# A four-layer graph network with experts on 8 cores: an expert stream, a ring of tiles and counters for each group of graphs

## The chip, the cores and the metric

The program runs on all 8 NeuronCores of one Trainium2 chip. The cores do not talk to each other: each takes 8 of the 64 graphs and a full copy of the weights. A core has five engines with their own instruction queues: PE (TensorE, matmuls, with the weight load shown apart as PEld), DVE (VectorE), ACT (ScalarE), POOL (GpSimd) and SP (SyncE, which only issues DMAs here). Each queue runs strictly in the order in which the program was written, and semaphores tie the queues together. The metric is the device time, in microseconds (us), of the slowest of the 8 cores. The kernel before takes 606.55 us (median of 3 runs, 603.98 to 608.04).

## The reference

`x` has 64 graphs of 128 nodes and 128 features. Four layers follow; each adds a graph part and an expert part to `x`, both on a layer norm of `x`:

```
x = x + graph_part_n(layernorm(x), adj, ...)     n = 0..3
x = x + experts_n(layernorm(x), ...)

0: masked attention over the nodes       | 8 experts, hidden 512, relu,  top 2
1: two graph convolutions, then four     | 8 experts, hidden 128, gelu,  top 2
   LSTMs over windows of 1, 2, 3, 4 nodes|
2: attention over 256 edges              | 16 experts, hidden 256, relu, top 2, layer norm after
3: three-part neighbour sums ("hops"):   | 8 experts, hidden 256, gelu,  top 2
   diagonal, upper, lower part of adj    |
```

The kernel computes every expert for every token and multiplies by a weight that is zero for all but two experts:

```
for e in range(E):
    h = act(tokens @ w1[e] + b1[e])
    out = out + combine[:, e:e+1] * (h @ w2[e] + b2[e])
```

## The kernel before, in words

**Two groups.** The 8 graphs of a core are two groups of 4; a tile holds one group, 128 partitions by 512 columns of f32. Each group goes through the layers in turn: norm, graph part, norm, routing, experts (a "mixture"). What one group does has no data in common with the other, apart from the weights.

**A mixture** (class `Mixture`, L771) works in units, one for each 128 rows of an expert's hidden size: 32 units in layer 0, 8 in layer 1, 32 in layer 2, 16 in layer 3. A unit k goes through seven parts:

- `Up` (L882 to L884, PE): three 512-column matmuls, since tokens and weights are split into a high and a low half (high x high, low x high, high x low);
- `Hid` (L940, ACT): the activation out of PSUM, into the tile `hidden(k)`;
- `Spread` (L912, PE): once for each expert, its weight for every token over all partitions;
- `Scale` (L959, DVE): hidden times weight, in place;
- `High` (L977, ACT) and `Low` (L996, DVE for half of the units, POOL for the others): the two halves of the scaled tile;
- `Down` (L1040 to L1042, PE): three matmuls that add into the group's bank `down`.

`Tail` (L1065, L1072, L1078; L1082 to L1103 for layer 2) turns the result and adds it to x.

**What the mixtures share.** `hidden(k)` is one of 5 tiles of the group, free again when `Low` has read it. The two halves are in a ring of 5 pairs, `hid_high` and `hid_low`, that belongs to the whole core; a pair is free when `Down` has read it (`half_freed`). All counters (`up_ready`, `down_ready`, ...) belong to the core too, so the eight mixtures form one stream: group 0 of layer 0, group 1 of layer 0, group 0 of layer 1, and so on, and no part of a mixture may start before the same part of the mixture before (`former`) has ended.

**What sets the order.** All instructions are written in one list by a planner (`merged`): each stage gives its ticks a cost by engine, and the planner takes, again and again, the tick that could start first by those costs. `YIELD` and `DELAY` shift single rows of it. Each engine's queue is that list, cut to the engine. Stages beside the mixtures: `Norm` (L461 to L482), `Attention`, `Routing` (transposes L499, gates L650, weights out at L674), `Convolutions` (L1141 to L1192), `Lstm` (four of them, inputs L1271 and L1286, states L1297 and L1300), `AddHidden` (L1397), `Edges` (L1562 on, its last add is L1787), `Hops` (L1817, L1824).

**DMA.** SP loads the first weights at the start. The weights of layer 2 take the place of those of layer 0: SP waits for the last `Down` of group 1 in layer 0. Those of layer 3 take the LSTM's place and wait for group 1's last LSTM. `Split` (L415 ACT, L424 DVE and POOL) makes the high and low halves.

**Hops.** The three parts of `adj` are cut out on POOL (L1853, three instructions) in the first tick of group 0's `Hops`, into a table of the edges that is free by then.

## Time and profile before

| | us |
|---|---|
| median of 3 runs | 606.55 |
| the profiled execution, its slowest core, first to last instruction | 605.1 |
| the other cores of that execution | 590.6 to 604.8 |
| PE busy / DVE / ACT / POOL | 524.0 / 392.0 / 313.1 / 190.3 |

The profile gives no time of the profiled execution beside its span; the span lies 1.45 us under the median. "Busy" is the union of an engine's instructions; a matmul's end is modelled, so PE's busy time is not work at its peak. PEclk is the clock that TensorE was granted, as a share of full speed: its two levels are 1.00 (2.4 GHz) and 0.50 (1.2 GHz), and a stretch shows their mean.

### The profile page before, as it was taken

The numbers are of one execution on the slowest core, as the hardware profiler recorded it, in microseconds if no ns is written. First come the engines' busy times: TensorE is split into PE (matmuls) and PEld (weight loads), VectorE is DVE, ScalarE is ACT, GpSimd is POOL, SyncE is SP. The second block draws the span as 40 slices with busy tenths as digits, with TensorE's granted clock in tenths as the row PEclk, the third lists the DMA queues.
The fourth block names the chain that finished last, engine by engine and source line by source line (L and its number), as shares of the span: only waits on it lengthen the run. The fifth ranks groups of instructions, "written<-read, shape, count | busy, mean of one in ns | idle before, by whom it ended". The sixth has DMA issues, their size and how long they took to land.

```text
span 605.1 us, 9166 instructions; the slowest of 8 cores (590.6 to 605.1 us)
## 1 busy us (share of the span) xinstructions
PE 524.0 (87%) x2133; PEld 368.0 (61%) x2133; DVE 392.0 (65%) x988; ACT 313.1 (52%) x570; POOL 190.3 (31%) x173
## 2 busy tenths in 40 slices
PE   3537989999999988999796779999989999889896
PEld 2334656666777765756685555676655666656563
DVE  2887988887656654245735356665865777688764
ACT  0715676677555414253432156655664765654773
POOL 3431534345121210012320113431514454355342
PEclk9956899999999955567757678999996999879999
DMA  8910000000000250000001100000000000000000
GB/s 238 310 71 2 1 2 0 2 2 1 1 2 1 82 197 1 1 0 2 2 1 67 74 0 2 1 2 1 2 1 0 2 2 0 2 0 2 17 2 17
DMA packets 2788, 16.75 MB, mean 28 GB/s; under 512 B 305, under 2 KB 305, under 8 KB 1074
## 3 DMA queue, kind: packets, MB, share of 16 engines
q1 hardware_dynamic: 2738, 16.18, 8.3%
q8 instruction: 20, 0.33, 0.2%
q14 instruction: 30, 0.25, 0.1%
HBM read 15.65 MB, written 0.52 MB: 27 GB/s over the span
## 4 chain that ended last, share of the span: by engine, by line
PE 66%; DVE 15%; issue 9%; ACT 6%; DMA 1%; POOL 1%; DVEq 1%; POOLq 0%; ACTq 0%; SPq 0%
PE group_psum L1286 8%; PE group_psum L882 7%; PE down L1040 6%; PE down L1041 5%; PE down L1042 5%; PE group_psum L883 5%; PE group_psum L884 5%; PE group_psum L912 4%; PE group_psum L1271 3%; DVE group_work L959 3%; PE group_psum L1297 2%; DVE group_work L471 2%; ACT hid_high L977 1%; ACT group_work L940 1%; DVE hid_low L996 1%
## 5 line engine op out<-in xcount | busy, mean ns | idle before, releaser
L996 POOL TENSOR_TENSOR hid_low<-group_work,hid_high 128x512 fp32r<-128x512 f32 x88 | 118.8, 1351 | 266.6 <-ACT hid_high L977 225.6
L940 ACT ACTIVATE group_work<-group_psum,constants 128x512 f32<-128x512 f32 x176 | 118.6, 684 | 87.8 <-PE group_psum L884 81.0
L959 DVE TENSOR_TENSOR group_work<-group_work,group_psum 128x512 f32<-128x512 f32 x176 | 115.8, 681 | 63.1 <-PE group_psum L912 47.2
L977 ACT ACTIVATE hid_high<-group_work 128x512 fp32r<-128x512 f32 x176 | 106.3, 626 | 50.5 <-DVE group_work L959 39.9
L996 DVE TENSOR_TENSOR hid_low<-group_work,hid_high 128x512 fp32r<-128x512 f32 x88 | 66.8, 759 | 22.1 <-ACT hid_high L977 20.8
L1040 PE MATMUL down<-hid_high,big_high 128*128 128x512 f32 x128 | 57.1, 446 | 5.5 <-DVE hid_low L996 4.6
L882 PE MATMUL group_psum<-tokens_high,big_high 128*128 128x512 f32 x128 | 56.9, 445 | 3.3 <-ACT group_work L940 2.5
L1041 PE MATMUL down<-hid_low,big_high 128*128 128x512 f32 x128 | 51.9, 405 | 0.0
L1042 PE MATMUL down<-hid_high,big_low 128*128 128x512 f32 x128 | 51.8, 405 | 0.0
L884 PE MATMUL group_psum<-tokens_high,big_low 128*128 128x512 f32 x128 | 51.6, 403 | 0.0
L883 PE MATMUL group_psum<-tokens_low,big_high 128*128 128x512 f32 x128 | 51.3, 401 | 0.0
L912 PE MATMUL group_psum<-own_weights,selector 48*128 48x512 bf16 x80 | 32.5, 409 | 8.2 <-DVE group_work L959 7.8
L1338 ACT ACTIVATE group_work<-group_psum 128x256 f32<-128x256 f32 (+4 forms) x42 | 17.8, 451 | 36.7 <-PE group_psum L1300 21.4
L882 PEld LDWEIGHTS group_psum<-tokens_high,big_high 128*128 128x128 f32 x128 | 24.6, 192 | 19.4 <-issue 16.2
L1040 PEld LDWEIGHTS down<-hid_high,big_high 128*128 128x128 f32 x128 | 25.1, 196 | 18.0 <-issue 13.7
L424 POOL TENSOR_TENSOR big_low<-big_raw,big_high 128x512 fp32r<-128x512 f32 x16 | 21.1, 1330 | 30.1 <-ACT big_high L415 30.1
L1286 PE MATMUL group_psum<-tokens_high,mid_high 128*128 128x128 f32 (+3 forms) x72 | 30.3, 421 | 0.0
L912 PEld LDWEIGHTS group_psum<-own_weights,selector 48*128 48x128 bf16 x80 | 7.4, 94 | 37.6 <-issue 37.2
L1042 PEld LDWEIGHTS down<-hid_high,big_low 128*128 128x128 f32 x128 | 25.0, 195 | 6.1
L884 PEld LDWEIGHTS group_psum<-tokens_high,big_low 128*128 128x128 f32 x128 | 24.6, 192 | 5.9
L471 DVE TENSOR_SCALAR group_work<-x_all,group_means,group_rstd 128x128 f32<-128x128 f32 x64 | 26.1, 468 | 2.9 <-POOL group_rstd L482 2.8
L1041 PEld LDWEIGHTS down<-hid_low,big_high 128*128 128x128 f32 x128 | 25.2, 197 | 4.5 <-issue 0.5
(261 smaller groups left out, 1005.6 us busy)
## 6 DMA issues: line engine op xcount, KB each, us to landing
big_raw<-in_experts SPq DMA_DIRECT2D x8, 1024.0 KB, 13.3
mid_raw<-in_lstm SPq DMA_DIRECT2D x2, 1024.0 KB, 24.1
mid_raw<-in_experts SPq DMA_DIRECT2D x2, 1024.0 KB, 6.4
small_raw<-in_experts SPq DMA_DIRECT2D x1, 1024.0 KB, 27.0
constants<-in_constants SPq DMA_DIRECT2D x1, 972.5 KB, 7.9
x_all<-in_x SPq DMA_DIRECT2D x2, 256.0 KB, 11.5
out<-x_all SPq DMA_DIRECT2D x2, 256.0 KB, 2.0
constants<-in_constants SPq DMA_DIRECT2D x1, 487.5 KB, 5.8
```

Of the source, the lines that this page charges most:

```text
L882: pe.matmul(bank, w.high[:, mix.first(k)], high_x, start=True, stop=False)
L883: pe.matmul(bank, w.high[:, mix.first(k)], low_x, start=False, stop=False)
L884: pe.matmul(bank, w.low[:, mix.first(k)], high_x, start=False, stop=True).then_inc(mix.up_ready, 1)
L912: pe.matmul(mix.side.spread[:, :], chip.selector[:, e:e + 1].to_broadcast([3 * MOST, P]), chip.own_weights[mix.g][:, :], start=True, stop= ...
L940: act.activation(mix.hidden(k), mix.side.up[k % mix.UPS][:, :], mix.layer.act, bias=self.chip.const(f"b1_{mix.layer.n}")[:, k:k + 1]).then ...
L959: dve.tensor_tensor(mix.hidden(k), mix.hidden(k), mix.side.spread[:, :], ALU.mult).then_inc(mix.scaled_ready, 1)
L977: act.activation(mix.halves(k)[0], mix.hidden(k), ACT.Copy).then_inc(mix.high_ready, 1)
L996: return engine.tensor_tensor(low, mix.hidden(k), high.bitcast(F32), ALU.subtract)
L1040: pe.matmul(bank, w.high[:, mix.second(k)], high, start=False, stop=False)
L1041: pe.matmul(bank, w.high[:, mix.second(k)], low, start=False, stop=False)
L1042: pe.matmul(bank, w.low[:, mix.second(k)], high, start=False, stop=(k == mix.K - 1)).then_inc(mix.down_ready, 1)
L1286: mm = pe.matmul(self.by_window(self.gate(s, j)), self.weight(0, w_half, j), self.windows(x_half, s), start=False, stop=(s == 0 and n == 2 ...
```

## The change

- Each group gets counters of its own for its mixtures, and `former` is now the mixture of the same group one layer before. A mixture of one group no longer waits for one of the other group: their units may stand mixed in every queue.
- Each group gets 5 `hid_high` tiles of its own. `hid_low` of a group lies in the same memory as its 5 `hidden` tiles: `Low` writes where it reads. A tile is free for `Hid` of unit k only when `Down` of unit k-5 has read it; the separate wait for a free pair is gone.
- The parts of `adj` for the hops get a tile and a stage of their own (`HopParts`), which stands right behind the edge tables at the start.
- SP waits for the last `Down` of both groups before it loads layer 2, and for both groups' last LSTM before it loads layer 3.
- `YIELD` and `DELAY` have new numbers, and with the waits they give a new order of all instructions.

```
-        self.hid_high = [self.sb(f"hid_high{n}", [P, COLS], F32R) for n in range(Mixture.NH)]
-        self.hid_low = [self.sb(f"hid_low{n}", [P, COLS], F32R) for n in range(Mixture.NH)]
...
+            if n < Mixture.NS:
+                with chip.nc.sbuf_tensor(f"{tag}work{n}", [P, COLS], F32) as shared:
+                    self.work.append(shared)
+                self.low.append(self.sb(f"hid_low{n}", [P, COLS], F32R))
...
+        self.high = [self.sb(f"hid_high{n}", [P, COLS], F32R) for n in range(Mixture.NS)]
...
-        self.m = count_of(chip, "mixtures", 1)
+        self.m = count_of(side, "mixtures", 1)
...
-        self.up_ready, self.hid_ready = chip.sem("up_ready"), chip.sem("hid_ready")
+        self.up_ready, self.hid_ready = side.sem("up_ready"), side.sem("hid_ready")
...
-        u = (self.units + k) % self.NH
-        return self.chip.hid_high[u][:, :], self.chip.hid_low[u][:, :]
...
+        return self.side.high[k % self.NS][:, :], self.side.low[k % self.NS][:, :]
...
-            mix.wait_low(act, k - mix.NS)
+            act.wait_ge(mix.down_ready, mix.units + k - mix.NS + 1)
...
-        mix.wait_half_freed(act, k)
...
-                pe.wait_ge(*mix.earlier[mix.m - GROUPS])
+            if mix.former:
+                pe.wait_ge(*mix.former.done)
...
+class HopParts(Stage):
+    ticks = 1
+    COSTS = ("G.8",)
...
-DELAY = {"layer_one": 19.0, "tables": 0, "split2": 24.0, "split3": 64.0, "second": 14.0}
+DELAY = {"layer_one": 25.0, "tables": 2, "split2": 6.0, "split3": 64.0, "second": 16.0}
...
-                mixture = Mixture(chip, routings[-1], splits[layer.n], mixtures[-1] if mixtures else None)
+                mixture = Mixture(chip, routings[-1], splits[layer.n], mixtures[-GROUPS] if layer.n else None)
...
-                sp.wait_ge(second.down_ready, second.units + second.K)
+                for mixture in (first, second):
+                    sp.wait_ge(mixture.down_ready, mixture.units + mixture.K)
...
-                sp.wait_ge(*lstms[1].done)
+                for lstm in lstms:
+                    sp.wait_ge(*lstm.done)
```

The order, at three places of PE's queue. Line numbers are those of the file that the rows come from; a number behind a tile's name tells the group or the buffer (`tokens_high1`, `down1` and `group1_psum0` belong to group 1).

First place: PE, where group 0 begins its convolutions. Before, they stand among the units of group 1's first mixture (L1141 and L1151 are the convolutions; L1040 to L1042 and L882 to L884, with `down1` and `tokens_high1`, are group 1's Down and Up):

```order
L1141 MATMUL group0_psum0<-constants,group0_work6 128x128 x4
L1040 MATMUL down1<-hid_high2,big_high 128x512
L1041 MATMUL down1<-hid_low2,big_high 128x512
L1042 MATMUL down1<-hid_high2,big_low 128x512
L1040 MATMUL down1<-hid_high3,big_high 128x512
L1041 MATMUL down1<-hid_low3,big_high 128x512
L1042 MATMUL down1<-hid_high3,big_low 128x512
L1151 MATMUL group0_psum1<-group0_work0,constants 128x512
```

After (L1045 is the Tail of group 0's first mixture, L1121 to L1138 its convolutions, L1251 and L1266 its first LSTM; L544, L505 and L554 belong to the attention of group 1):

```order
L544 MATMUL group1_psum0<-group1_work1 128x128 x4
L505 MATMUL group1_psum2<-constants,group1_work1 128x128 x4
L1045 MATMUL down0<-constants,group0_work5 128x128 x4
L1121 MATMUL group0_psum0<-constants,group0_work6 128x128 x4
L1131 MATMUL group0_psum1<-group0_work0,constants 128x512
L505 MATMUL group1_psum1<-constants,group1_work5 128x128 x4
L1138 MATMUL group0_psum2<-constants,group0_work2 128x128 x4
L554 MATMUL group1_psum2<-group1_work2,group1_work0 128x128 x4
L1121 MATMUL group0_psum0<-constants,group0_work3 128x128 x4
L1251 MATMUL group0_psum0<-lstm_selector,lstm_bias_rows 128x512
L1266 MATMUL group0_psum0<-tokens_high0,mid_high 128x512
```

Group 1's attention has moved behind the last Down of group 0, and no unit of a mixture stands among these rows: the first Up of group 1 comes only inside group 0's second LSTM.

Second place: PE, where group 1 begins its second LSTM. Before, units of group 0's mixture of layer 1 stand around it (L882 to L884 with `small_high` and `tokens_high0`; L1271 and L1286 are the LSTM):

```order
L882 MATMUL group0_psum1<-tokens_high0,small_high 128x512
L883 MATMUL group0_psum1<-tokens_low0,small_high 128x512
L884 MATMUL group0_psum1<-tokens_high0,small_low 128x512
L1271 MATMUL group1_psum0<-lstm_selector,lstm_bias_rows 128x512
L1286 MATMUL group1_psum0<-tokens_high1,mid_high 128x256
L1286 MATMUL group1_psum0<-tokens_low1,mid_high 128x256
```

After (L1634, L1687, L1644 and L1652 are group 0's edge attention; L1251 and L1266 the LSTM):

```order
L1634 MATMUL group0_psum2<-group0_edge_running_t,edge_last_t 128x16 x2
L1687 MATMUL group0_psum0<-group0_edge_node,edge_ends_at 128x16 x2
L1644 MATMUL group0_psum1<-group0_edge_shifted,edge_src_t 128x16 x2
L1652 MATMUL group0_psum0<-group0_work2,edge_ends_at 128x512
L1251 MATMUL group1_psum0<-lstm_selector,lstm_bias_rows 128x512
L1266 MATMUL group1_psum0<-tokens_high1,mid_high 128x256
L1266 MATMUL group1_psum0<-tokens_low1,mid_high 128x256
```

Group 0's mixture of layer 1 is gone from here (it stands earlier now, among group 1's mixture of layer 0), and group 0's edge attention has come in its place.

Third place: PE, in the middle of group 1's edge attention. Before (L1640, L1646 and L1654 are the edge attention, the others units of group 0's mixture of layer 2):

```order
L1640 MATMUL group1_psum0<-constants,group1_edge_score 16x128 x2
L1040 MATMUL down0<-hid_high4,big_high 128x512
L1041 MATMUL down0<-hid_low4,big_high 128x512
L1042 MATMUL down0<-hid_high4,big_low 128x512
L912 MATMUL group0_psum2<-own_weights0,selector 128x512
L882 MATMUL group0_psum1<-tokens_high0,big_high 128x512
L883 MATMUL group0_psum1<-tokens_low0,big_high 128x512
L884 MATMUL group0_psum1<-tokens_high0,big_low 128x512
L1646 MATMUL group1_psum1<-constants,group1_work3 128x16 x2
```

After (L1634 to L1687 are the edge attention, L872 to L874 and L901 the units):

```order
L1634 MATMUL group1_psum2<-group1_edge_running_t,edge_last_t 128x16 x2
L872 MATMUL group0_psum1<-tokens_high0,big_high 128x512
L873 MATMUL group0_psum1<-tokens_low0,big_high 128x512
L874 MATMUL group0_psum1<-tokens_high0,big_low 128x512
L1687 MATMUL group1_psum0<-group1_edge_node,edge_ends_at 128x16 x2
L901 MATMUL group0_psum2<-own_weights0,selector 128x512
L1644 MATMUL group1_psum1<-group1_edge_shifted,edge_src_t 128x16 x2
L1652 MATMUL group1_psum0<-group1_work2,edge_ends_at 128x512
L1687 MATMUL group1_psum2<-group1_edge_node,edge_ends_at 128x16 x2
L1659 MATMUL group1_psum1<-group1_work2,edge_ends_at 128x512
```

Units stand more thinly here than before: 84 matmuls from the first to the last of this edge attention, 50 of them its own, where there were 128 with the same 50.

## Rows read from the trace of the kernel before

**Rows 1.** Page, part 2: PE's busy tenths and granted clock in 40 slices.

```profile
PE   3537989999999988999796779999989999889896
PEclk9956899999999955567757678999996999879999
```

**Rows 2.** Cores: span and mean granted clock of the fastest and slowest core.

```profile
core 5: 590.6 us, clock 0.898
core 6: 605.1 us, clock 0.858
```

**Rows 3.** Windows, slowest core: length, busy PE, PEld, DVE, ACT, POOL; PEclk, DMA share, GB/s.

```profile
0.00:49.00 49.00, 20.42 (x77) 16.34 (x77) 33.49 (x88) 14.48 (x31) 18.19 (x25) 0.81 0.62 191
49.00:65.00 16.00, 13.37 (x39) 8.18 (x39) 12.59 (x47) 10.90 (x23) 2.85 (x2) 0.72 0.01 2
65.00:123.30 58.30, 53.72 (x227) 36.39 (x227) 51.13 (x119) 40.29 (x79) 24.71 (x20) 1.00 0.00 1
123.30:205.30 82.00, 80.78 (x373) 58.70 (x371) 55.69 (x103) 50.05 (x93) 24.97 (x20) 1.00 0.00 1
205.30:329.00 123.70, 110.27 (x420) 81.79 (x420) 59.48 (x171) 41.49 (x85) 21.27 (x20) 0.62 0.11 35
329.00:389.00 60.00, 51.36 (x191) 34.24 (x192) 34.82 (x129) 27.41 (x44) 14.85 (x15) 0.75 0.10 36
389.00:424.00 35.00, 34.26 (x176) 25.63 (x175) 19.25 (x37) 20.40 (x34) 9.41 (x8) 1.00 0.00 1
424.00:451.00 27.00, 25.64 (x111) 18.07 (x109) 19.28 (x54) 18.17 (x31) 10.04 (x9) 1.00 0.00 1
451.00:527.50 76.50, 68.98 (x269) 46.70 (x268) 54.97 (x125) 45.70 (x77) 32.76 (x30) 0.91 0.00 1
527.50:573.90 46.40, 39.92 (x167) 26.27 (x165) 35.06 (x97) 26.81 (x45) 20.55 (x18) 0.93 0.02 6
573.90:602.70 28.80, 25.30 (x97) 15.66 (x96) 16.23 (x25) 17.44 (x30) 10.68 (x8) 1.00 0.00 1
```

**Rows 4.** Page, part 5: Up's second matmul; busy, mean ns of one, idle before.

```profile
L883 PE MATMUL group_psum<-tokens_low,big_high 128*128 128x512 f32 x128 | 51.3, 401 | 0.0
```

**Rows 5.** Timeline, PE: start, length; two neighbours at full clock, two at half.

```profile
142.33 0.39 PE L1042 MATMUL down<-hid_high,big_low 128*128 128x512 f32 x1
142.56 0.40 PE L882 MATMUL group_psum<-tokens_high,big_high 128*128 128x512 f32 x1
...
243.25 0.63 PE L882 MATMUL group_psum<-tokens_high,small_high 128*128 128x512 f32 x1
243.68 0.63 PE L883 MATMUL group_psum<-tokens_low,small_high 128*128 128x512 f32 x1
```

**Rows 6.** Timeline, group 0: Tail of layer 0, fourth LSTM's first matmul, sum behind it.

```profile
123.29 0.60 ACT L1072 ACTIVATE group_work<-down 128x512 f32<-128x512 f32 x1 [0.40 <-PE down L1042]
...
195.96 0.37 PE L1271 MATMUL group_psum<-lstm_selector,lstm_bias_rows 32*128 32x256 f32 x1
...
218.85 0.69 DVE L1397 TENSOR_TENSOR group_work<-tokens_high,tokens_low 128x512 f32<-128x512 f32 x1
```

**Rows 7.** Timeline, group 1: the same three places.

```profile
205.31 0.60 ACT L1072 ACTIVATE group_work<-down 128x512 f32<-128x512 f32 x1 [1.02 <-PE down L1042]
...
294.29 0.55 PE L1271 MATMUL group_psum<-lstm_selector,lstm_bias_rows 32*128 32x256 f32 x1 [0.32 <-issue]
...
328.84 0.69 DVE L1397 TENSOR_TENSOR group_work<-tokens_high,tokens_low 128x512 f32<-128x512 f32 x1
```

**Rows 8.** Waits: who waited for whom, us in total, times, longest.

```profile
PE down L301 <- DVE bias L322: 4.8, 1, 4.8
ACT hid_high L977 <- PE down L1042: 10.1, 7, 3.1
```

**Rows 9.** Lines: the hops' first matmuls, with what ended PE's idle time.

```profile
L1817 PE MATMUL group_psum<-edge_ends_at,group_work 128*128 128x384 f32 x16 | 6.0, 495 | 1.9 <-POOL edge_ends_at L1853 1.1 <-ACT group_work L1832 0.8
```

**Rows 10.** Page, part 6: weight loads, KB each, median us to landing.

```profile
big_raw<-in_experts SPq DMA_DIRECT2D x8, 1024.0 KB, 13.3
```

More of the change, by code:

```diff
@@ L900, in needs @@
             return [(mix.scale, e * mix.layer.HT - 1)]
-        former = [(mix.former.spread, mix.former.layer.E - 1)] if mix.former else []
-        return [(mix.routing, mix.routing.ticks - 1)] + former
+        return [(mix.routing, mix.routing.ticks - 1)]
     def pe(self, pe, e):
@@ L951, in needs @@
         mix = self.mix
-        former = [(mix.former.scale, mix.former.K - 1)] if mix.former and k == 0 else []
-        return [(mix.hid, k), (mix.spread, k // mix.layer.HT)] + former
+        return [(mix.hid, k), (mix.spread, k // mix.layer.HT)]
     def dve(self, dve, k):
@@ L969, in needs @@
         mix = self.mix
-        former = [(mix.former.high, mix.former.K - 1)] if mix.former and k == 0 else []
-        return [(mix.scale, k)] + mix.half_freed(k) + former
+        return [(mix.scale, k)]
     def act(self, act, k):
@@ L987, in needs @@
         mix = self.mix
-        former = [(mix.former.low, mix.former.K - 1)] if mix.former and k == 0 else []
-        return [(mix.high, k)] + mix.half_freed(k) + former
+        return [(mix.high, k)]
     def low_half(self, engine, k):
@@ L1845, in pool, with __init__ @@
     def pool(self, pool, t):
-        chip = self.chip
-        if t == 0 and self.earlier:
-            self.norm.wait_xn(pool)
-            for sem, value in self.earlier:
-                pool.wait_ge(sem, value)
-            for k, compare, sign in ((0, ALU.is_equal, 1), (1, ALU.is_gt, 1), (2, ALU.is_gt, -1)):
-                pool.affine_select(out=self.parts[:, k * P:(k + 1) * P], in_=chip.const("adj_t"), compare_op=compare,
-                                   fill=0.0, base=0, pattern=[[-sign, P]], channel_multiplier=sign)\
-                    .then_inc(self.parts_ready, 1)
-        if t == 1:
-            add_bias(pool, chip, self.norm, "hop_b", self.bias_added)
+        if t == 1:
+            add_bias(pool, self.chip, self.norm, "hop_b", self.bias_added)
+class HopParts(Stage):
+    ticks = 1
+    COSTS = ("G.8",)
+    def __init__(self, chip):
+        self.chip, self.ready = chip, chip.sem("hops_parts_ready")
+        chip.hop_parts = chip.sb("hop_parts", [P, 3 * P])
+    def pool(self, pool, t):
+        chip = self.chip
+        pool.wait_ge(chip.setup.constants_loaded, 16)
+        for k, compare, sign in ((0, ALU.is_equal, 1), (1, ALU.is_gt, 1), (2, ALU.is_gt, -1)):
+            pool.affine_select(out=chip.hop_parts[:, k * P:(k + 1) * P], in_=chip.const("adj_t"), compare_op=compare,
+                               fill=0.0, base=0, pattern=[[-sign, P]], channel_multiplier=sign)\
+                .then_inc(self.ready, 1)
 def ticks_of(*stages):
@@ L1900, in merged @@
             needs = stage.needs(t)
-            if row.at == 0 and row.after:
-                needs = needs + [row.after]
+            if row.at == 0:
+                needs = needs + row.after
             if all(tick in ended for tick in needs):
-                ready = max([row.clock] + [ended[tick] + (row.delay if tick == row.after else 0.0) for tick in needs])
+                ready = max([row.clock] + [ended[tick] + (row.delay if row.at == 0 and tick in row.after else 0.0) for tick in needs])
                 start = min([max(ready, free[engine]) for engine, _ in stage.costs(t) if engine.isupper()], default=ready)
@@ L1958, in program @@
                 else:
-                    stages = [Hops(side, norm, routings[3 * GROUPS - 1].done if g == 0 else None)]
+                    stages = [Hops(side, norm)]
                 routing_norm = Norm(side, g, [stages[-1].done])
                 routings.append(Routing(side, routing_norm, layer))
-                mixture = Mixture(chip, routings[-1], splits[layer.n], mixtures[-1] if mixtures else None)
+                mixture = Mixture(chip, routings[-1], splits[layer.n], mixtures[-GROUPS] if layer.n else None)
                 mixtures.append(mixture)
@@ L1976, in program @@
             Row([lstm_split, splits[1]], (first.up, 0), gap=1.5, yields=YIELD["splits"][1]),
-            Row([splits[2]], (second.down, second.K - 1), DELAY["split2"], gap=1.5, yields=YIELD["splits"][2]),
-            Row([splits[3]], (lstms[1], lstms[1].ticks - 1), DELAY["split3"], gap=1.5, yields=YIELD["splits"][3])])
+            Row([hop_parts], (tables, tables.ticks - 1)),
+            Row([splits[2]], [(mixture.down, mixture.K - 1) for mixture in (first, second)], DELAY["split2"], gap=1.5, yields=YIELD["splits"][2]),
+            Row([splits[3]], [(lstm, lstm.ticks - 1) for lstm in lstms], DELAY["split3"], gap=1.5, yields=YIELD["splits"][3])])
         with nc.Block() as block:
```

67 lines of the change are left out of this document (28 added, 39 removed).

## The prediction, made before the changed kernel ran

> **What bounds the kernel now.** I read the cores first: they end between 590.6 and 605.1 us, and the core that ends last has the lower granted clock [rows 2]. So the spread between cores is a spread of TensorE's clock, and the slowest core sets the metric. Next the page's slices: PE is busy in nearly all of them, but the clock is at full only up to about 205 us and again from 389 us; between them it falls to 0.5 to 0.7 [rows 1]. Busy time misleads here. A wide matmul is shown as 401 ns long [rows 4], yet at full clock its successor starts 0.23 us later, and at half clock 0.43 us later [rows 5]. The windows therefore matter more than the shares [rows 3]: 82 us hold 373 records at clock 1.00, and the 123.7 us behind them only 420 at clock 0.62. The long stretch is group 1's graph part of layer 1, from the Tail of its first mixture at 205.3 us to the sum behind its LSTMs at 328.8 us, 123.5 us [rows 7]; the same stretch of group 0, with units of group 1's mixture between its steps, took 95.6 us [rows 6]. Where the other group fills PE, a chain of small dependent steps costs less, since the clock stays up. Group 1's chain ends last. So the question is when group 1 finishes each step, and what stands beside it.
>
> **The change, stage by stage along group 1's chain.** I counted PE's matmul instructions in the two program orders between the same marks (the trace has some 4 to 12% more records than that for a stretch, so counts are compared with counts, and times come from the rows). The dense rate is 82.0 us for 359 instructions, 0.228 us each, and the densest stretch has 176 records in 35 us, 0.199 each [rows 3].
>
> - A, start to the last Down of group 0's first mixture. Before: it starts at 49.0 and ends at 123.3 us [rows 3, 6], 250 instructions in 74.2 us. Now 212, as most of group 1's attention has gone: 212 x 74.2/250 = 63 us. Layer 1's tables are set up later (DELAY's layer_one is 25 instead of 19), away from the bias row that PE waits for 4.8 us once [rows 8], of which I take 1.5 us. End at 49.0 - 1.5 + 63 = **110**; bounds 96 (212 at the dense rate of 0.228) and 122 (nothing saved but the 1.5 us).
> - B, from there to the first matmul of group 0's fourth LSTM, 204 instructions. Group 1's attention (16 of them), the convolutions and three LSTMs stand almost alone, with only the Ups of 10 units and the Downs of 5 of group 1's mixture late among them. The nearest rows are the same steps covered, 196.0 - 123.3 = 72.7 us [rows 6], and uncovered, 294.3 - 205.3 = 89.0 us [rows 7]. I take **80**: uncovered like the second, but without a whole mixture queued between its steps.
> - C, to the last Down of group 1's first mixture, 326 instructions, dense, with group 0's mixture of layer 1 mixed in: by 0.199 and 0.228 it is 65 to 74, I take **70**. This mark then falls at 260 us, where it was 205.3: 55 us are lost to group 1 here.
> - D, to the end of group 1's LSTMs. 321 instructions where 375 stood; group 0's edge attention has replaced its mixture. Before 123.7 us at clock 0.62, so 321 x 123.7/375 = **106**. Bounds 95.6 [rows 6] and 123.5 [rows 7].
> - E, to group 1's edge attention: 210 instead of 167, but now group 0's mixture of layer 2 fills it. By the dense rate 48, by the rate of before (60.0/167) 75. I take **56**, near the dense end, since the covered stretches of before ran at clock 1.00.
> - F, that edge attention: 84 instead of 128, its own 50 in a chain. By count 23, unchanged 35; **31**.
> - G, to the first Spread of group 1's mixture of layer 2: 46 instead of 111; by count 11, unchanged 27; **20**, since norm and routing are a chain.
> - H, that mixture: 242 instead of 244. Before 76.5 us at clock 0.91; at the dense rate 55; **66**.
> - I, to the first Spread of the last mixture: 125 instead of 147; by count 39.5, unchanged 46.4; PE was busy only 39.9 us of it, so the chain sets it: **46**.
> - J, the last mixture: 107 instead of 96, late Downs of group 0 among them; 28.8 x 107/96 = 32, I take **31** of 28.8 to 32; then 2.4 us to the span's end, as before (605.1 - 602.7).
>
> Sum: 110 + 80 + 70 + 106 + 56 + 31 + 20 + 66 + 46 + 31 + 2.4 = 618.4 us. The profiled span of before is 605.1, 1.45 us under the median, so the forecast is 618.4 + 1.5 = **620 us**, 2.2% over the 606.55. In the same ledger D to the end falls from 399.8 to 358.4 us, a gain of 41 us, which does not pay for the 55 us.
>
> **Edits that I cost at nothing.** Cutting the parts of adj early: POOL was waited for 1.1 us in the hops [rows 9], beside other mixtures' units; gone, the next wait there is ACT's 0.8. Three POOL instructions now stand at the start, where POOL is busy 18.2 of 49 us. The wait of High for a free pair, 10.1 us in 7 [rows 8], is gone, but Hid now waits for Down of five units before: five tiles for one unit's way through seven parts, as before. SP's load of layer 2 now waits for both groups' last Down and is released at 260 instead of 205 us: it takes 13.3 us to landing [rows 10], in 4 pieces behind each other, and ACT's first cast of it stands behind group 1's convolutions, some 15 us after the mark. If that cover is gone, ACT stands still at the cast, and group 1's LSTM behind it in ACT's queue, for the difference. SP's load of layer 3 still waits for group 1's LSTMs, which end last; nothing else is queued behind it on SP but the output.
>
> **Weighing a rule.** All 8 cores run this dense work, and the slowest core's clock reads 1.00 over 140 us on end, 65 to 205.3 [rows 3]. The Trainium skill's page "TensorE: Matmul & The Clock Gate" (Part 1: The HAM clock gate) says that dense matmuls on three cores of a die bring the die to 13/16 of its clock. By the trace the dense stages C, E, H and J stand as summed; what the rule would make of them is the fourth rival.
>
> **The rivals.**
> 1. *Faster: the clock stays up through both LSTM stretches.* Place: B and D. The deciding point is a granted clock of 0.8 or more in D. For it: group 0's stretch ran at 1.00 with a mixture beside it [rows 3, 6], and counts per time are not far off in E to H. Price: B 72.7 (-7), D 95.6 (-10), F 25 (-6), H 58 (-8): 620 - 31 = 589 us. Against: no unit stands between the steps of B's and D's LSTMs in the new order until late. 0.28.
> 2. *No change: half of that.* B 76, D 99, H 62: 620 - 15 = 605 us. For it: the gain of 41 and the loss of 55 us are of one size. 0.20.
> 3. *Slower still: the ring of its own is no ring.* A tile is free only after Down, so Hid stands in ACT's queue where both groups' work is queued behind it. The wait that it takes the place of was up to 3.1 us long and came 7 times [rows 8]; all seven at that length are 22 us, less what is hidden 20: 640 us. It decides once Hid's waits for Down sum above 10 us. Against: with 5 tiles PE was the slower part in the dense stretch, busy 80.8 of 82 [rows 3]. 0.10.
> 4. *The clock is limited where both groups' mixtures fill PE.* The nearest row is the mixture at 451 to 527.5 us, whose clock is 0.91 [rows 3]: dense stages of 70 + 56 + 66 + 31 = 223 us at 0.91 take 22 us more, 642 us. Every other dense window at 1.00 speaks against it [rows 3]. 0.02. By the figure of that page of the Trainium skill, 13/16, it would be an estimated 51 us, 671.
>
> **How the numbers follow.** The forecast has 0.40. Its bounds have half widths of 13, 8, 5, 14, 14, 6, 8, 11, 4 and 2 us (A to J); taken as independent and each as even between its bounds, eight in ten sums lie within 22 us, 598 to 642. With the rivals the range is 590 to 642: it leaves out about half of the first rival and of the third, and the fourth, together 0.2. One per cent, 6 us, is about what can be told from no change. Faster: nearly all of the first rival and a tenth of the forecast's spread, 0.30; within 1%: most of the second and a part of the forecast, 0.22; slower 0.48.
>
> **What would show it.** Each mark has its row in the changed kernel's trace: last Down of group 0's first mixture at 110, first matmul of its fourth LSTM at 190, last Down of group 1's first mixture at 260, end of its LSTMs at 366, its edge attention 422 to 453, its mixture of layer 2 from 473 to 539. The granted clock should be near 0.5 in about 112 to 165 and 265 to 335 and 1.00 in 190 to 260. The prediction is wrong if the mark at 260 comes before 245, or if D takes under 98 us; and the third rival is right if ACT waits at Hid for Down by more than 10 us in all.

## The result and the profile after

The changed kernel takes 617.05 us (median of 4 runs) against 606.22 us of the kernel before, run beside it. The highest run, 654.42 us, was a disturbed execution, with the cores of one die slower and at a lower clock; such runs, here and below, are in the medians and left out of the ratios. The ratio is 1.0167, 95% interval 1.0129 to 1.0205: slower, by about 11 us. The forecast was 620 us.

The profiled execution has a span of 613.2 us on its slowest core, where before had 605.1 [rows 2]. These are the cores of the changed kernel that end first and last, from the view of cores (span, mean granted clock):

```profile
core 4: 613.2 us, clock 0.848
...
core 6: 609.5 us, clock 0.853
```

The cores are closer to each other than before: 3.7 us between first and last instead of 14.5, and the fastest core lost more than the slowest. The two rows of PE in the page's 40 slices (busy tenths; granted clock in tenths), to be laid beside [rows 1]:

```profile
PE   2638999478999999878799999999868999978897
PEclk9967999665869999975575869999787999999789
```

Before, the clock was at full from slice 6 to 14 and then fell for long once, in slices 15 to 25, where group 1's LSTMs stand. Now it falls for long twice: in slices 8 to 12 (107 to 184 us), where group 0's convolutions and LSTMs stand almost alone, and in 18 to 24 (261 to 368 us), where group 1's do. The stages A to J of the prediction, as windows of the slowest core (length; busy us and count of PE, PEld, DVE, ACT, POOL; granted clock; DMA share; GB/s), answer to [rows 3]:

```profile
62.00:108.00 46.00, 44.28 (x181) 31.44 (x180) 37.75 (x63) 34.06 (x60) 21.65 (x17) 1.00 0.01 1
108.00:184.00 76.00, 60.50 (x229) 44.18 (x227) 38.09 (x119) 29.72 (x66) 10.27 (x9) 0.66 0.00 1
184.00:261.00 77.00, 71.68 (x331) 50.55 (x330) 55.36 (x130) 46.96 (x85) 26.57 (x22) 1.00 0.00 1
261.00:367.00 106.00, 94.30 (x383) 72.52 (x383) 51.08 (x136) 36.27 (x73) 18.48 (x17) 0.65 0.12 40
367.00:421.00 54.00, 52.60 (x217) 34.10 (x216) 41.82 (x107) 37.42 (x64) 22.36 (x18) 1.00 0.11 40
421.00:449.00 28.00, 25.17 (x127) 17.70 (x125) 14.29 (x26) 13.82 (x23) 5.76 (x5) 0.88 0.01 1
449.00:468.00 19.00, 13.99 (x52) 9.77 (x52) 12.37 (x55) 7.01 (x12) 6.72 (x8) 0.73 0.00 0
468.00:534.50 66.50, 64.08 (x263) 42.84 (x263) 47.89 (x111) 44.30 (x75) 30.75 (x25) 0.97 0.00 1
534.50:578.50 44.00, 36.55 (x147) 24.13 (x147) 29.30 (x88) 22.35 (x38) 13.38 (x14) 0.92 0.00 1
578.50:608.50 30.00, 28.36 (x102) 18.27 (x103) 18.46 (x28) 18.62 (x31) 13.71 (x10) 0.89 0.00 1
```

The loss arises in the second row. For 76 us PE has 229 records, about 3 a us, where the same steps of group 0 before had 321 records in 72.7 us at full clock, as this row of the kernel before shows (same columns):

```profile
123.30:196.00 72.70, 71.48 (x321) 51.33 (x319) 49.95 (x92) 45.11 (x82) 22.34 (x18) 1.00 0.00 1
```

The units that no longer stand in B stand in C, the third row. The mark that ends B and the next, from the timeline (start, length; the Tails of group 0's and group 1's first mixture, with group 0's fourth LSTM between them), answer to [rows 6, 7]:

```profile
108.02 0.60 ACT L1052 ACTIVATE group_work<-down 128x512 f32<-128x512 f32 x1 [2.05 <-PE down L1023]
...
184.10 0.34 PE L1251 MATMUL group_psum<-lstm_selector,lstm_bias_rows 32*128 32x256 f32 x1
...
261.32 0.60 ACT L1052 ACTIVATE group_work<-down 128x512 f32<-128x512 f32 x1 [2.59 <-PE down L1023]
```

Group 1's first mixture ends at 261 us, 56 us later than before; from there to the end it takes 352 us instead of 400. 48 us of the 56 come back: by the prediction's counts 1135 of PE's instructions stand behind that mark, where 1268 stood, since more of group 0's work is done by then.

### The profile page after: what moved, and what is told of

Same layout as the page of the kernel before. It is cut to its first block, busy times and chain, and to the rows that moved or that the text cites. A ratio compares the mean times of both kernels' runs of the same rounds, so it can differ in the third digit from the quotient of the medians.

```text
span 613.2 us, 8822 instructions; the slowest of 8 cores (609.5 to 613.2 us)
## 1 busy us (share of the span) xinstructions
PE 525.5 (86%) x2133; PEld 370.7 (60%) x2133; DVE 390.4 (64%) x988; ACT 313.8 (51%) x568; POOL 192.2 (31%) x173
## 4 chain that ended last, share of the span: by engine, by line
PE 68%; DVE 12%; issue 9%; ACT 7%; POOL 2%; DMA 1%; DVEq 0%; ACTq 0%; SPq 0%; POOLq 0%
PE group_psum L1266 8%; PE group_psum L872 7%; PE down L1021 7%; PE down L1022 5%; PE down L1023 5%; PE group_psum L874 5%; PE group_psum L873 5%; PE group_psum L901 3%; PE group_psum L1251 3%; ACT group_work L927 2%; PE group_psum L1277 2%; DVE group_work L945 2%; ACT group_hid_high L961 2%; PE group_psum L656 2%; PE group_psum L505 1%
## 5 line engine op out<-in xcount | busy, mean ns | idle before, releaser
L978 POOL TENSOR_TENSOR group_hid_low<-group_work,group_hid_high 128x512 fp32r<-128x512 f32 x88 | 119.4, 1361 | 247.2 <-ACT group_hid_high L961 247.2
L961 ACT ACTIVATE group_hid_high<-group_work 128x512 fp32r<-128x512 f32 x176 | 106.6, 626 | 47.0 <-DVE group_work L945 46.5
L978 DVE TENSOR_TENSOR group_hid_low<-group_work,group_hid_high 128x512 fp32r<-128x512 f32 x88 | 70.6, 804 | 14.1 <-ACT group_hid_high L961 13.9
L872 PE MATMUL group_psum<-tokens_high,big_high 128*128 128x512 f32 x128 | 59.1, 462 | 5.6 <-ACT group_work L927 4.2
L1021 PE MATMUL down<-group_hid_high,big_high 128*128 128x512 f32 x128 | 58.1, 454 | 4.8 <-POOL group_hid_low L978 2.4
L874 PE MATMUL group_psum<-tokens_high,big_low 128*128 128x512 f32 x128 | 53.3, 417 | 0.0
L1022 PE MATMUL down<-group_hid_low,big_high 128*128 128x512 f32 x128 | 53.2, 416 | 0.0
L1023 PE MATMUL down<-group_hid_high,big_low 128*128 128x512 f32 x128 | 52.9, 414 | 0.0
L872 PEld LDWEIGHTS group_psum<-tokens_high,big_high 128*128 128x128 f32 x128 | 25.6, 200 | 23.4 <-issue 20.1
L1021 PEld LDWEIGHTS down<-group_hid_high,big_high 128*128 128x128 f32 x128 | 25.6, 200 | 17.6 <-issue 13.4
L901 PE MATMUL group_psum<-own_weights,selector 48*128 48x512 bf16 x80 | 31.4, 399 | 3.3 <-DVE group_work L945 2.9
L1266 PE MATMUL group_psum<-tokens_high,mid_high 128*128 128x128 f32 (+3 forms) x72 | 31.6, 439 | 0.0
L874 PEld LDWEIGHTS group_psum<-tokens_high,big_low 128*128 128x128 f32 x128 | 25.9, 202 | 6.5
L1023 PEld LDWEIGHTS down<-group_hid_high,big_low 128*128 128x128 f32 x128 | 25.8, 201 | 6.3
L1022 PEld LDWEIGHTS down<-group_hid_low,big_high 128*128 128x128 f32 x128 | 25.9, 202 | 4.6 <-issue 0.5
L505 PE MATMUL group_psum<-constants,group_work 128*128 128x128 f32 x72 | 16.3, 349 | 14.3 <-DVE group_work L477 11.5
```

Source lines behind the costliest of these rows:

```text
L872: pe.matmul(bank, w.high[:, mix.first(k)], high_x, start=True, stop=False)
L874: pe.matmul(bank, w.low[:, mix.first(k)], high_x, start=False, stop=True).then_inc(mix.up_ready, 1)
L901: pe.matmul(mix.side.spread[:, :], chip.selector[:, e:e + 1].to_broadcast([3 * MOST, P]), chip.own_weights[mix.g][:, :], start=True, stop= ...
L961: act.activation(mix.halves(k)[0], mix.hidden(k), ACT.Copy).then_inc(mix.high_ready, 1)
L978: return engine.tensor_tensor(low, mix.hidden(k), high.bitcast(F32), ALU.subtract)
L1021: pe.matmul(bank, w.high[:, mix.second(k)], high, start=False, stop=False)
```

## The experiments

The theory: the loss is made by the order, and the tiles, counters and waits of the change cost nothing. The first rival: the structure costs it, above all the ring whose tile is free only after Down. The marks below are PE's first or last instruction of a stage on the slowest core; the prediction's rows end D later, at the sum behind the LSTMs [rows 6, 7].

### The new structure in the old order

The planner got its old numbers back, and rules that let no part of a mixture be planned before the same part of the mixture ahead of it in the old stream has ended. Tiles, waits, counters and early adjacency parts stay those of the changed kernel. (The two lines on YIELD and DELAY are in words.)

```
-YIELD, DELAY = the changed kernel's
+YIELD, DELAY = those of before
+            if mix.ahead:      # in the planner's needs of Up; likewise for the other parts
+                before.append((mix.ahead.up, mix.ahead.K - 1))
```

> The changed kernel's tiles, waits and early adjacency parts, but the list of instructions planned as before: old numbers, and no part of a mixture planned before the same part of the other group's mixture has ended. Theory (the order costs the time: group 1's first mixture ends at 261 instead of 205 us): that mark comes back to 203 to 210 us and the time to 600 to 609 us, no different from the kernel before. Rival (the structure costs it: a tile is free only after Down, for which ACT waits 28.3 us in the changed kernel): 612 us or more.

606.5 us, ratio to before 1.0001 (0.9977 to 1.0024). The windows of A to D (same columns as above):

```profile
48.30:118.60 70.30, 65.42 (x267) 45.50 (x268) 62.03 (x164) 52.71 (x104) 30.76 (x24) 0.94 0.00 1
118.60:199.00 80.40, 77.21 (x312) 54.92 (x311) 48.55 (x91) 43.71 (x79) 22.36 (x18) 0.87 0.00 1
199.00:212.00 13.00, 12.97 (x74) 10.45 (x75) 5.90 (x16) 5.50 (x12) 2.57 (x2) 1.00 0.01 2
212.00:327.50 115.50, 101.27 (x400) 75.47 (x399) 55.40 (x158) 40.40 (x82) 21.36 (x20) 0.67 0.11 37
```

B has 312 records, and the mark stands at 212 us, 2 us later than expected, with no effect on the time. So the loss goes when the order does, with the structure kept. Two limits stay. The list is near the old one but not the same: B took 80.4 us at clock 0.87 where it had 72.7 at 1.00, and C has 74 records where it had 54. And the early adjacency parts are in this run; alone they gain about 0.5% (below), so rings, counters and waits may cost about as much.

### The new numbers on the old structure

```
-YIELD, DELAY = those of before
+YIELD, DELAY = the changed kernel's        (all else as before)
```

> The kernel before with nothing changed but the planner's numbers, which are those of the changed kernel. By program order 8 matmuls of group 1's attention move behind group 0's first mixture, and group 1's first mixture ends 272 matmuls behind the start of group 0's fourth LSTM instead of 52. Theory (the order): slower than before, 610 to 622 us, the last Down of group 1's first mixture at 245 to 260 us. Rival (the structure): 603 to 609 us.

645.78 us, ratio 1.063 (1.0583 to 1.0678): slower, and by far more than expected. The mark is at 247 us, as expected, but a later stage is hit too. Stage G, between group 1's edge attention and its mixture of layer 2:

```profile
437.00:489.20 52.20, 44.28 (x162) 29.98 (x161) 31.36 (x72) 28.79 (x51) 21.04 (x17) 0.87 0.00 1
```

52 us, where the changed kernel has 19: in one stream group 1's mixture has to stand behind all that is left of group 0's. So with these numbers the new structure saves 29 us (645.78 against 617.05), and numbers and structure can't be judged one by one.

### Six tiles in the ring

The order is the changed kernel's to the instruction; Hid waits for Down of six units before. The sixth tile is the group's next work tile, with a sixth `hid_high` beside it (not shown).

```
-    NS, UPS = 5, 2
+    NS, UPS = 6, 2
...
-        if k >= mix.NS:
-            before.append((mix.down, k - mix.NS))
+        if k >= 5:
+            before.append((mix.down, k - 5))
```

> The changed kernel with six tiles in each group's ring instead of five, and the same order of instructions: Hid waits for Down of six units before. Theory (the order; the ring's waits are hidden behind PE's queue): ACT's waits for Down fall from 28.3 us to under 15 us and the time stays within 3 us of 617. Rival (the ring): the time falls by more than 6 us, to 610 or less.

623.39 us, ratio to before 1.0253 (1.0187 to 1.0318), against 1.0167 (1.0129 to 1.0205) for five tiles: no faster, rather slower by an amount that the intervals don't separate, and 6 us off the 617 that the theory expected within 3. ACT's waits at Hid (waited for; us in all, times, longest), first of the changed kernel, then of this one:

```profile
ACT group_work L927 <- PE group_psum L874: 58.8, 60, 6.0
...
ACT group_work L927 <- PE down L1023: 28.3, 30, 4.8
```

```profile
ACT group_work L929 <- PE group_psum L876: 67.6, 67, 5.5
...
ACT group_work L929 <- PE down L1025: 5.9, 2, 4.2
```

The wait for Down fell by 22 us, and ACT waited 9 us more for Up instead. Stage C kept its 77.1 us. The ring's wait is real, but taking most of it away did not shorten the kernel: the rival falls.

### Extra matmuls against the half clock

```
+def warm(pe, chip, g, psum, n):
...
+        for _ in range(n):
+            pe.matmul(by_graph(psum[:, :]), chip.ident_r[:, :], chip.ident_r[:, :].unsqueeze(1).to_broadcast([P, GB, P]),
+                      start=True, stop=True)
...
+            warm(pe, chip, g, self.projected0.psum, WARM_CONV[1])
             self.gathered.wait_taken(pe)
```

> The changed kernel with extra 512-column matmuls, whose results are overwritten by the matmul behind them, ahead of the waits of PE in both groups' convolutions (8, 6 and 8), ahead of the first LSTM (6) and ahead of each input step of the other LSTMs (2): 46 for each group, about 10 us of PE at full clock. Theory (stages B and D, 76 and 106 us, are long since PE runs at clock 0.65 there and is busy at it): the clock rises to 0.85 or more in B or D, D falls to 90 to 98 us and the time to 596 to 610 us. Rival (a chain of steps sets B and D, whatever the clock): both stages keep their length or grow by the extra matmuls, 617 to 632 us.

626.16 us, ratio to before 1.031 (1.0263 to 1.0357), so slower than the changed kernel. Stages B, C and D:

```profile
107.70:187.00 79.30, 66.99 (x268) 48.59 (x266) 38.29 (x119) 29.93 (x66) 9.28 (x10) 0.76 0.00 1
187.00:266.10 79.10, 73.79 (x338) 51.86 (x338) 55.25 (x130) 46.91 (x84) 26.68 (x23) 1.00 0.00 1
266.10:377.60 111.50, 101.23 (x427) 75.83 (x428) 51.06 (x136) 36.10 (x72) 18.38 (x17) 0.74 0.12 38
```

The clock rose from 0.66 to 0.76 in B and from 0.65 to 0.74 in D, and both stages grew, by 3 and 6 us. A higher clock, bought with work that stands ahead of the chain, was worth less than it cost. This run does not price the clock alone, since D holds 44 records more than in the changed kernel.

### The adjacency parts alone

```
+        hop_parts = HopParts(chip)
...
-                    stages = [Hops(side, norm, routings[3 * GROUPS - 1].done if g == 0 else None)]
+                    stages = [Hops(side, norm)]
```

> The kernel before with one part of the change alone: the parts of the adjacency are cut out at the start, in a tile of their own. Theory (this part is worth nothing: POOL was waited for 1.1 us in a stretch that other units fill): 604 to 609 us, a ratio within 0.5% of 1. Rival (the early POOL work delays the start, or the missing wait shortens the hops): 3 us or more either way.

602.86 us, ratio 0.9953 (0.9915 to 0.999): a gain of about half a per cent, 0.1 to 0.85 by the interval, at the edge of what can be told.

### Only the attention put back

```
+        order = attention_early(order, chains[1].ticks, mixtures[0])
```

The function takes group 1's 34 ticks of norm, attention and routing out of the changed kernel's list and puts each where the list of before has it, counted in ticks of group 0's first mixture.

> The changed kernel with group 1's first norm, attention and routing put back to where they stood before, between the units of group 0's first mixture; nothing else is moved, the first unit of group 1 still stands inside group 0's second LSTM. Theory 1 (the late attention alone is the loss): A grows by 8 to 12 us to about 118, B falls from 76 to 60 or less, the time falls to 605 to 612 us. Theory 2 (B has a floor of its own of about 72 us, the length of group 0's chain, so the loss is that group 1's units do not stand beside it): A grows by 8 to 12 us, B falls by 0 to 5 us, the time rises to 619 to 629 us.

633.32 us, ratio 1.0459 (1.0402 to 1.0516): 16 us slower than the changed kernel, 4 us beyond what theory 2 expected. A, B, C and D:

```profile
48.80:128.00 79.20, 68.20 (x253) 46.59 (x253) 60.06 (x152) 45.76 (x88) 27.52 (x24) 0.88 0.00 1
128.00:202.60 74.60, 56.15 (x190) 39.13 (x190) 29.00 (x70) 26.02 (x53) 7.55 (x6) 0.63 0.00 1
202.60:279.70 77.10, 71.80 (x330) 50.49 (x330) 55.29 (x130) 46.84 (x84) 26.66 (x23) 1.00 0.00 1
279.70:381.60 101.90, 89.94 (x382) 68.71 (x382) 51.20 (x136) 36.08 (x72) 18.59 (x17) 0.68 0.12 42
```

B lost 39 records and only 1.6 us. Group 0's chain takes about as long with much beside it as with little: 73 us with units beside it before, 75 to 76 almost alone. Group 1's attention was put beside it for nothing by the change, which was the cheap place for it; moved back into A it costs 19 us there, where 8 to 12 were expected. That the change should have put group 1's units there as well is argued so far, not shown; the next run tries it.

### The first mixture put back too

```
+        order = units_early(order, chains[1].ticks, chains[2].ticks, mixtures[0], mixtures[1])
```

Here group 1's first mixture moves as well, to where the kernel of the next section has it; the rest of the list is the changed kernel's.

> The changed kernel with group 1's attention, routing and first mixture moved to where the run a_numbers4 has them (278, 272 and 85 matmuls in A, B and C); all else keeps the changed kernel's order, so group 1's convolutions still stand behind group 0's mixture of layer 1. Theory 1 (the mark at the end of group 1's first mixture is what the time follows): the mark falls from 261 to 205 to 215 us and the time to 565 to 590 us. Theory 2 (the mark only moves the loss: group 1's chain then waits in PE's queue behind group 0's LSTMs and mixture, with no mixture beside them): the mark falls likewise, D grows from 106 to 145 to 165 us and the time is 605 to 625 us.

620.2 us, ratio 1.0239 (1.0189 to 1.0289). C ends at 215 us, 46 us earlier than in the changed kernel, and nothing is gained. D:

```profile
215.30:373.00 157.70, 126.64 (x492) 92.67 (x493) 72.13 (x213) 51.04 (x98) 26.24 (x25) 0.66 0.07 27
```

Group 1's convolutions stand in PE's queue behind group 0's LSTMs and its small mixture, and wait there: the first starts at 274.6 us, 59 us behind the mark. So the mark at the end of group 1's first mixture is no measure by itself. The reading that fits these runs is that in each stretch a chain of one group needs the other group's units beside it, and that the chain's own instructions must stand early enough in the queue. Neither move brought the time back, so which single part of the order costs the 11 us stays open.

### Other numbers, with separate streams and with one

```
-DELAY = {"layer_one": 25.0, "tables": 2, "split2": 6.0, "split3": 64.0, "second": 16.0}
+DELAY = {'layer_one': 0, 'tables': 0, 'split2': 49.0, 'split3': 69.0, 'second': 5}
...
-         "mixtures": [[0.0, 0.0], [-0.5, -0.5], [0.0, -0.5], [-0.25, -0.5]],
+         'mixtures': [[0.0, 0.0], [-0.25, -0.25], [0.0, 0.0], [0.25, -0.25]],
...
```

> The changed kernel with other numbers for the planner: group 1's attention is early again, its first units stand among the last of group 0's first mixture (278 matmuls up to its end instead of 212) and beside all of group 0's convolutions and LSTMs (272 instead of 204), and the units of the later mixtures mix at their ends. Theory (free streams are worth something once the cover stands beside group 0's chain): group 1's first mixture ends at 203 to 213 us and the time is 590 to 604 us. Rival (what the order puts beside the chain is all that counts, free streams add nothing to the order of before): 604 to 612 us.

592.46 us, ratio 0.9786 (0.9712 to 0.9859): faster than both kernels. A to D, then G and H:

```profile
47.50:126.80 79.30, 73.61 (x292) 50.52 (x293) 64.22 (x164) 57.55 (x112) 34.61 (x27) 0.92 0.01 1
126.80:195.70 68.90, 66.39 (x286) 47.89 (x285) 43.33 (x85) 38.87 (x71) 16.00 (x13) 0.93 0.00 1
195.70:210.50 14.80, 14.80 (x86) 11.62 (x86) 8.53 (x21) 5.94 (x15) 4.60 (x3) 1.00 0.01 2
210.50:324.90 114.40, 100.86 (x393) 76.23 (x392) 58.40 (x163) 39.76 (x80) 22.44 (x20) 0.65 0.11 37
...
418.70:440.80 22.10, 21.86 (x96) 15.19 (x94) 18.50 (x56) 14.90 (x26) 8.23 (x8) 1.00 0.00 1
440.80:511.90 71.10, 67.95 (x281) 44.60 (x281) 58.32 (x129) 46.98 (x81) 38.97 (x30) 1.00 0.00 1
```

The mark is back at 210 us, and PE is busy 66 of the 69 us of B. Against before, cut at the same instructions of PE, the gain lies later: D took 119.5 us and takes 114.4, G 28.4 and 22.1, H 76.5 at clock 0.91 and 71.1 at 1.00, where units of both groups are mixed at the mixtures' ends. The same numbers on the kernel before (with early adjacency parts) show what the separate streams and rings are worth:

> The kernel before with early adjacency parts and the numbers of the run a_numbers4, but with one stream of mixtures and one shared ring. By program order units of group 1's first mixture stand 9 matmuls deep in A instead of 38, and its last Down is 140 matmuls behind the start of group 0's fourth LSTM instead of 85. Theory (free streams make the gain of a_numbers4, 592.5 us): 600 to 615 us. Rival (numbers alone make it): 588 to 596 us.

611.72 us, ratio 1.0088 (1.0051 to 1.0125). Its mark comes at 221 us, D takes 117 and J 34 us. So with these numbers 19 us are the new structure's (611.72 against 592.46). Another set of numbers on the old structure, again with early adjacency parts:

> The kernel before with early adjacency parts and other numbers for the planner, with one stream of mixtures as before; group 0's mixture of layer 2 waits a little longer, its edge attention stands almost wholly behind group 1's LSTMs (303 matmuls in D instead of 375, 183 in E instead of 167). Theory (the numbers alone give what the fourth run of this set gives): 590 to 604 us. Rival (free streams are needed for it): 604 to 612 us.

614.42 us, with runs of 607.68, 611.92, 616.92 and 618.59 that gave no ratio. The two lowest lie in the rival's range, none in the theory's. Its C took 36 us at clock 0.52. That is one order of the old structure that gained nothing, and no verdict on all of them. Last, planner costs read from the trace, with numbers to go with them:

```
-            return [("P", 1.9 if p == 1 else 1.3)]
+            return [("P", 3.8 if p == 1 else 1.3 if t else {2: 3.0, 3: 2.2, 4: 2.0}[p])]
...
-            inputs = [("p", 1.4)] if t + self.UNIT < self.ticks else []
+            inputs = [("p", 2.8 if p < 4 else 2.3)] if t + self.UNIT < self.ticks else []
```

> The changed kernel with planner costs that follow the trace (first LSTM step 3.8 instead of 1.9 us, LSTM inputs 2.0 to 3.0 instead of 1.3 and 1.4, a unit's parts 0.7 instead of 0.5 to 0.64, Spread 0.3 instead of 0.21) and numbers that go with them. The order: 250 matmuls in A, 254 in B, 175 in C, 307 in D; group 0's edge attention is spread over D and E. Theory (a planner that knows how long the chain is puts the cover where the chain waits): D falls to 95 to 106 us and the time is 575 to 592 us. Rival (at half clock the costs are wrong again): 592 to 610 us.

593.92 us, ratio 0.9804 (0.9745 to 0.9864). B is the shortest of all kernels here, C is longer than before:

```profile
122.60:186.60 64.00, 61.26 (x268) 44.14 (x266) 41.16 (x81) 36.07 (x66) 17.15 (x14) 0.95 0.00 1
186.60:224.20 37.60, 34.12 (x179) 25.59 (x179) 27.22 (x75) 19.76 (x39) 10.93 (x9) 1.00 0.00 1
224.20:328.30 104.10, 91.46 (x341) 70.75 (x341) 47.20 (x114) 36.61 (x73) 19.75 (x17) 0.64 0.10 41
```

D fell to 104 us as expected, but the time stayed 2 us above the theory's range and lies in the rival's: it is the same gain as with the other set, reached by another road.

### Extra matmuls where PE is idle anyway

```
+WARMED, WARM_CONV, WARM_FIRST, WARM_INPUTS = (1,), (0, 6, 4, 6), 4, 0        (on the kernel of a_numbers4)
```

> The kernel of the run a_numbers4 with 20 extra 512-column matmuls, whose results are overwritten, ahead of PE's waits in group 1's convolutions (6, 4 and 6) and ahead of its first LSTM (4), all in the stretch of 212 to 235 us where PE stood idle for 2 to 4 us at a time and the clock had fallen. Theory (the half clock of D, 0.65, is worth winning back where PE is idle anyway): the clock in D rises to 0.75 or more, D falls from 114 to 102 to 110 us and the time to 580 to 589 us. Rival (group 1's chain of dependent steps sets D, and the extra matmuls stand ahead of it): D and the time stay within 4 us or grow, 590 to 600 us.

589.93 us, ratio 0.9753 (0.9696 to 0.981), not to be told from 0.9786 (0.9712 to 0.9859). D, cut at the end of the convolutions, first without and then with the extra matmuls:

```profile
210.50:235.00 24.50, 18.35 (x81) 14.70 (x81) 14.44 (x64) 5.89 (x13) 3.83 (x5) 0.65 0.51 171
235.00:325.00 90.00, 82.61 (x313) 61.63 (x313) 43.97 (x100) 33.92 (x69) 18.61 (x15) 0.65 0.00 1
```

```profile
210.50:235.00 24.50, 19.04 (x96) 15.02 (x95) 14.91 (x67) 6.21 (x13) 3.83 (x5) 0.86 0.53 172
235.00:325.00 90.00, 82.30 (x312) 61.83 (x312) 43.68 (x99) 33.23 (x67) 18.63 (x15) 0.64 0.00 1
```

The clock of the convolutions rose from 0.65 to 0.86, and it fell back in the LSTMs. D took 114.5 us instead of 114.4, so the rival held for D. The clock rose where the convolutions wait for other engines, and not in the LSTMs. What a full clock over the LSTMs would be worth stays open: no kernel here reached one in D.

## Why the prediction came out, and where it did not

| stage | forecast | bounds | measured |
|---|---|---|---|
| A, ends at | 110 | 96 to 122 | 107.9 |
| B | 80 | 72.7 to 89.0 | 76.2 |
| C | 70 | 65 to 74 | 77.1 |
| D | 106 | 95.6 to 123.5 | 105.6 |
| E | 56 | 48 to 75 | 54.0 |
| F | 31 | 23 to 35 | 28.4 |
| G | 20 | 11 to 27 | 18.8 |
| H | 66 | 55 to 76.5 | 66.5 |
| I | 46 | 39.5 to 46.4 | 43.9 |
| J and the rest | 33.4 | 31.2 to 34.4 | 34.8 |

D is cut here at PE's last matmul of the LSTMs, 366.8 us. The forecast's 106 was scaled from 123.7 us that run on to the sum behind the LSTMs, which starts at 371.8 us here; by that mark D is 110.5 us and E 49.2, both still inside their bounds. So the close hit on D is in part one of marks.

- **The sum** is 613.2 against 618.4 us. The direction and the size hold, and so does the reason, group 1's units gone from beside group 0's chain: 56 us lost by the end of C (forecast 55), 48 regained behind it (forecast 41).
- **C was mis-sized, and lies outside its bounds.** I took one rate for each instruction, and the lower bound mixed two counts: 0.199 divides the trace's 176 records by 35 us, while that stretch has 128 instructions, 0.273 us each. Half of its records are small matmuls of the edge attention. In C, 203 of the 326 are Up and Down of units, whose starts lie 0.27 to 0.28 us apart on average, 56.6 us; the 89 of the fourth LSTM are 0.14 us apart, 12.6 us. A rate has to be taken for each kind. PE's idle time is a part too: 5.3 of C's 77 us, where the 82 us that gave 0.228 had 1.2. The ring does not explain it: with six tiles C took 77.1 us again. The longest idle time of PE in C is one of Up behind ACT's Hid:

```profile
232.16 0.48 PE L872 MATMUL group_psum<-tokens_high,small_high 128*128 128x512 f32 x1 [1.48 <-ACT group_work L927]
232.47 0.40 PE L873 MATMUL group_psum<-tokens_low,small_high 128*128 128x512 f32 x1
```

- **J, with what follows it, lies 0.4 us above its bounds**: 34.8 us at a clock of 0.89, where I took the rate of a stretch at 1.00.
- **A and B were forecast too long by 2 and 4 us**, and by luck that hid most of the error of C: the mark behind C came at 261.2 where 260 was forecast. The reading of B was right in kind: in the run with the attention put back, B gave up 1.6 us when 39 records were taken from it.
- **B and D and the clock.** I forecast a clock near 0.5 for long parts of both; the means are 0.66 and 0.65, with dips, and 1.00 in C. The first rival's condition, 0.8 or more in D, did not come about. Its price is not refuted by the extra matmuls, which raised D's clock to 0.74 and its length to 111.5 us, since they are work themselves. The cores tell more: they run the same program, and where the clock was higher D was shorter. D on core 5 and core 6 of the kernel before, on core 2 and core 4 of the changed one, and on core 2 with extra matmuls in both groups (its core 7 is shown above):

```profile
205.50:311.80 106.30, 93.66 (x414) 70.59 (x414) 58.49 (x161) 40.59 (x83) 21.21 (x20) 0.78 0.13 40
205.20:324.70 119.50, 108.61 (x415) 80.68 (x414) 56.53 (x161) 40.74 (x83) 21.27 (x20) 0.63 0.11 36
...
261.50:361.00 99.50, 87.09 (x381) 66.59 (x382) 51.56 (x136) 35.92 (x72) 18.62 (x17) 0.71 0.14 43
261.20:366.80 105.60, 93.90 (x382) 72.36 (x382) 50.88 (x136) 36.07 (x72) 18.40 (x17) 0.64 0.12 40
...
266.10:367.30 101.20, 91.15 (x428) 68.15 (x428) 51.49 (x136) 35.57 (x72) 18.42 (x17) 0.83 0.13 42
```

  From 0.63 to 0.78 D fell by 13 us in one execution. So D goes with the clock, as the first rival had it. No run here holds the clock up in D on all cores without work that costs as much, and what makes the cores differ is not shown.
- **The first two rivals** did not come about in this kernel. Units beside group 0's chain, with a clock of 0.93 to 0.95 in B, came only with other numbers, and D's clock stayed at 0.64 and 0.65 even there.
- **The third rival, the ring, is refuted by the six-tile run, but its sign was badly chosen.** I said that it would hold if ACT waited at Hid for Down by more than 10 us. It waited 28.3 us, and taking 22 of them away gained nothing. A sum of waits is no price.
- **The limited clock** is refuted: C for 77 us and E for 54 us ran at 1.00 on all 8 cores; H read 0.97 and J 0.89. The Trainium skill's page "TensorE: Matmul & The Clock Gate" (Part 1: The HAM clock gate) states a limit of 13/16 where three cores of a die run dense matmuls; by that rule C would have read 0.81, and the trace does not agree.
- **Edits costed at nothing.** The adjacency parts are worth 0.1 to 0.85% alone, where I gave them nothing. The late load of layer 2 was covered, narrowly: ACT's first cast of it stands 13.4 us behind the mark, right behind ACT's step of the convolution and with no idle time before it:

```profile
274.18 0.62 ACT L1151 ACTIVATE group_work<-group_work 128x512 f32<-128x512 f32 x1
274.70 0.62 ACT L421 ACTIVATE big_high<-big_raw 128x512 fp32r<-128x512 f32 x1
```

- **What I did not ask** is how the same structure does with other numbers. I priced the order that the change came with; the same structure with another order came out 2.1% the other way, and those numbers on the old structure did not (0.9% slower).

## What to carry to other kernels

Where a change loosens constraints and gives a new order at once, try the new structure in the old order first: here that one run (1.0001) put the loss on the order, and other numbers then made the same structure 2% faster than before. Look for stretches that a chain of small steps sets, here B, which took 74.6 us with 190 records and 68.9 with 286, and ask whose units fill it and whether the other group's chain is queued behind it. Price a stage by kind of instruction, and price a wait by taking it away, not by its sum.

## What was not expected of the hardware

- Extra matmuls raised the granted clock of a stretch from 0.65 to 0.86, and the stage that it begins kept its length (114.5 against 114.4 us); behind them the clock was as low as before, 0.64. In LSTM stretches with PE busy 82 of 90 us the clock stayed at 0.65: busy time as the page counts it does not tell whether the clock holds.
- The cores of one execution differ by their clock in one stage: of the 14.5 us between first and last before, 13.2 lie in D (106.3 us at 0.78 and 119.5 at 0.63, above). The changed kernel's cores were 3.7 us apart in the profiled execution, at 0.846 to 0.857, but 7.4 and 9.0 us in two other runs.
